# Second-layer outputs moved to VectorE, expansions shared out anew, and a reordered start in a two-layer graph kernel

## The edit

The layer-1 outputs of groups 0 to 6 are computed by VectorE and only stored by GpSimd. GpSimd expands three of sixteen pairs from group 3 on, and one more in group 2. VectorE expands four pairs at the joint, into two buffers that lie where `blk` does. The `near_one` constant is made by ScalarE, as its first operation. For chunks 0 and 1 of group 0 there is no count of zeros; the pieces are checked late (62 late pieces in place of 60). The first `keep` goes ahead of a zero count. The exchange of the maximum has two transposes to one partition and one reduction less in sequence; the scaling of the features reads its factor from `feat` itself. In the last group half 0 is projected eight tiles earlier. The general path, not taken here, is changed too; that part, declarations and changed counts of constants are cut.

```diff
+        with nc.sbuf_tensor("wide_blk", [P, DVE_BUFS, EXP_TILES, SUPER], F32R) as wide_blk:
+            pass
...
+            if isinstance(u, int) and u == 0 and c < SLOTS:
+                return ()
...
-            return (30, 33, 37, 44, 52, 60, 60, 60)[w]
+            return (30, 32, 35, 41, 48, 56, 62, 62)[w]
...
-            return e in ((6, 13) if u < FIRST else (7, 15))
+            return e in ((6, 13, 14) if u == FIRST - 1 else (6, 13) if u < FIRST else (4, 9, 14))
+        def by_dve(u, e):
+            return (u, e) in ((0, 5), (0, 7), (0, 10), (1, 2))
         pool_items = sorted(item(u, e) for u in range(U) for e in range(ITEMS) if by_pool(u, e))
-        act_items = [n for n in range(U * ITEMS) if n not in pool_items]
+        dve_items = sorted(item(u, e) for u in range(U) for e in range(ITEMS) if by_dve(u, e))
+        act_items = [n for n in range(U * ITEMS) if n not in pool_items and n not in dve_items]
...
+            if n in dve_items:
+                return wide_blk[:, dve_items.index(n) % DVE_BUFS]
...
+                m = dve_items.index(n) - DVE_BUFS
+                return dve_items[m] if m >= 0 else None
...
-            pe.wait_ge(smax_col, 2)
-            pe.transpose(tb[0:2, 1, 0:P], smax[:, 0:2], eye[:]).then_inc(smax_T, 1)
+            for n in range(2):
+                pe.wait_ge(smax_col, n + 1)
+                pe.transpose(tb[0:1, 1, n * P:(n + 1) * P], smax[:, n:n + 1], eye[:]).then_inc(smax_T, 1)
             pe.wait_ge(w1T_sb, 1)
             transposes(0, 0)
-            pe.wait_ge(smax_one, 2)
-            pe.matmul(tb[:, 1, P:P + 2], ones, smax1[:, 2:4], start=True, stop=True).then_inc(smax_bc, 1)
+            pe.wait_ge(smax_one, 1)
+            pe.matmul(tb[:, 1, 2 * P:2 * P + 2], ones, smax1[:, 0:2], start=True, stop=True).then_inc(smax_bc, 1)
...
-                        if n in pool_items:
+                        if n in dve_items:
+                            pe.wait_ge(wide_dve, dve_items.index(n) + 1)
...
-            convolve(U - 1, 0, late_turn, half=1)
+            convolve(U - 1, 0, JB // 2, half=1)
             pe.wait_ge(bad_ready, 2)
             pe.matmul(tb[0:1, 2, 0:1], badc[:, 0:1], ones_col[:], start=True, stop=False)
             pe.matmul(tb[0:1, 2, 0:1], badc[:, 1:2], ones_col[:], start=False, stop=True).then_inc(bad_sum, 1)
             project(U - 1, (U - 1) % 2, half=0)
-            convolve(U - 1, late_turn, JB, half=1)
+            convolve(U - 1, JB // 2, JB, half=1)
             project(U - 1, (U - 1) % 2, half=1)
...
+            act.activation(near_one[:], ones_col[:], ACT.Copy, scale=-NEAR_ONE).then_inc(near_set, 1)
...
+            act.wait_ge(near_set, 1)
...
+            row_sum(TILES)
             act.wait_ge(s_prep, 1)
             act.activation(q_col[:], s_col[:, 1, :], ACT.Exp, scale=1.0 - SLOPE).then_inc(exps, 1)
-            act.activation(g_col, s_col[:, 1, :], ACT.Exp, scale=SLOPE).then_inc(exps, 1)
+            act.wait_ge(s_prep, 2)
+            act.activation(feat[:, :, F:F + 1].rearrange("p t o -> p (t o)"), s_col[:, 1, :], ACT.Exp, scale=SLOPE).then_inc(exps, 1)
             act.wait_ge(s1_prep, 1)
             act.activation(r_row[:, 0, :], r_row[:, 0, :], ACT.Exp, scale=-(1.0 - SLOPE)).then_inc(r0_sb, 1)
-            act.wait_ge(s_prep, 2)
...
-            count_zeros(0, 0)
-            for n in range(TILES, LEAD * PPQ):
+            for n in range(TILES + 1, LEAD * PPQ):
                 row_sum(n)
-            count_zeros(0, 1)
...
+                        if u == 0 and q == 0:
+                            keep(u, q)
                         count_zeros(n // PIECES, n // TILES % CH)
-                    keep(u, q)
+                    if u > 0 or q > 0:
+                        keep(u, q)
...
-            for e in range(5, 12):
+            for e in range(5, LATE_Y // EXP_TILES):
                 expand(0, e)
+            for e in range(0, 2):
+                expand(1, e)
             layer0_out(U - 1)
-            for e in range(12, LATE_Y // EXP_TILES):
-                expand(0, e)
-            expand(1, 0)
+            for e in range(2, 5):
+                expand(1, e)
             scale_y(U - 1)
             for u in range(1, FIRST):
-                for e in range(u == 1, LATE_Y // EXP_TILES):
+                for e in range(5 if u == 1 else 0, LATE_Y // EXP_TILES):
...
+            expand(2, 14)
             def layer1_out(w, par):
-                pool.wait_ge(mv_ready, U + w + 1)
-                pool.tensor_scalar(shift[:], mv[:, :, 0], -1.0, 0.0, ALU.mult, ALU.add).then_inc(shift_ready, 1)
-                root(U + w, rstd[:], vpe[:], var_ready, rstd_ready)
-                if w >= 2:
-                    pool.wait_ge(out_st[par], w // 2 * 16)
-                pool.wait_ge(shift_ready, U + w + 1)
-                pool.wait_ge(rstd_ready, U + w + 1)
-                for a in range(TILES):
-                    last = pool.tensor_scalar(blk[:, 2 + par, a * F:(a + 1) * F], x1_sum(w)[:, a, :], shift[:, a:a + 1],
-                                              rstd[:, a:a + 1], ALU.add, ALU.mult)
-                last.then_inc(o_ready, 1)
                 pool.wait_ge(o_ready, w + 1)
                 pool.dma_start(at(out_v, w), blk[:, 2 + par].rearrange("p (a f) -> p a f", f=F)
                                ).then_inc(out_st[par], 16)
-            after_out = [[(4, 7)], [(4, 15)], [(5, 7)], [(5, 15), (6, 7)], [(6, 15), (7, 7)], [(7, 15)], []]
-            expand(FIRST, 7)
-            expand(FIRST, 15)
+            after_root = [[(4, 4)], [(4, 9), (4, 14)], [(5, 4), (5, 9)], [(5, 14), (6, 4), (6, 9)], [(6, 14), (7, 4)], [(7, 9)],
+                          [(7, 14)]]
+            for e in (4, 9, 14):
+                expand(FIRST, e)
             for w in range(U - 1):
+                root(U + w, rstd[:], vpe[:], var_ready, rstd_ready)
                 layer1_out(w, w % 2)
-                for u, e in after_out[w]:
+                for u, e in after_root[w]:
                     expand(u, e)
...
-            dve.memset(near_one[:], -NEAR_ONE).then_inc(const_set, 1)
...
-            dve.wait_ge(smax_T, 1)
-            dve.tensor_reduce(smax1[:, 0:1], tb[0:2, 1, 0:P], AX_X, ALU.max).then_inc(smax_one, 1)
-            dve.wait_ge(smax_one, 1)
-            dve.wait_ge(eye_in, 16)
-            dve.tensor_scalar(smax1[:, 2:4], eye[0:2, 0:2], smax1[:, 0:1], None, ALU.mult).then_inc(smax_one, 1)
+            dve.wait_ge(smax_T, 2)
+            dve.tensor_reduce(smax1[:, 0:2], tb[0:1, 1, 0:2 * P].rearrange("o (k p) -> o k p", k=2), AX_X, ALU.max
+                              ).then_inc(smax_one, 1)
             dve.wait_ge(smax_bc, 1)
-            dve.tensor_copy(smax[:, 2:4], tb[:, 1, P:P + 2]).then_inc(smax_sb, 1)
+            dve.tensor_copy(smax[:, 2:4], tb[:, 1, 2 * P:2 * P + 2]).then_inc(smax_sb, 1)
...
+            dve.tensor_scalar(s_col[:, 0, :], feat[:, :, F], smax[:, 2:3], 0.0, ALU.add, ALU.max).then_inc(s_prep, 1)
             dve.wait_ge(s1_ready, 1)
             dve.tensor_scalar(r_row[:, 0, :], tb[:, 3, :], smax[:, 2:3], 0.0, ALU.add, ALU.max).then_inc(s1_prep, 1)
-            dve.tensor_scalar(s_col[:, 0, :], feat[:, :, F], smax[:, 2:3], 0.0, ALU.add, ALU.max).then_inc(s_prep, 1)
-            dve.wait_ge(const_set, 5)
-            dve.tensor_scalar(bad[:, U * EARLY:U * EARLY + 1], smax[:, 2:3], smax[:, 3:4], SPREAD, ALU.add, ALU.is_gt
-                              ).then_inc(s_prep, 1)
-            dve.wait_ge(s_prep, 3)
-            dve.memset(feat[:, :, F:F + 1], 1.0).then_inc(s_prep, 1)
-            dve.wait_ge(s_prep, 4)
...
+            def spread_check():
+                dve.tensor_scalar(bad[:, U * EARLY:U * EARLY + 1], smax[:, 2:3], smax[:, 3:4], SPREAD, ALU.add, ALU.is_gt
+                                  ).then_inc(bad_spread, 1)
...
-                dve.tensor_tensor(feat[:, 0:SCALED[1], 0:F + 1], feat[:, 0:SCALED[1], 0:F + 1],
-                                  g_col[:, 0:SCALED[1]].rearrange("p (t o) -> p t o", o=1).to_broadcast([P, SCALED[1], F + 1]),
+                dve.wait_ge(exps, 2)
+                dve.tensor_tensor(feat[:, 0:SCALED[1], 0:F], feat[:, 0:SCALED[1], 0:F],
+                                  feat[:, 0:SCALED[1], F:F + 1].to_broadcast([P, SCALED[1], F]),
...
+                        if not prev and q < QPC:
+                            if b == QUAD - 1:
+                                check(0, 1 + q, 0)
+                                if q == 1:
+                                    spread_check()
+                        elif b % 2 == 0 and not (last_super and ahead >= CH):
+                            m = q % QPC * 2 + b // 2
+                            if m < len(dve_early(v, c)):
+                                check(v, c, m)
...
+            def expand(u, e):
+                freed_by = used_by(item(u, e))
+                dve.wait_ge(kept, (u + 1) * QUADS)
+                if freed_by is None:
+                    dve.wait_ge(mm_done, STEPS)
+                else:
```

(141 more changed lines are left out.)

9 lines of the change are left out of this document (1 added, 8 removed).

## The computation

```python
def layer0(h, adj, W, a):
    Wh = h @ W
    s1, s2 = Wh @ a[:128, 0], Wh @ a[128:, 0]
    e = leaky_relu(s1[:, None] + s2[None, :], 0.2)
    e = where(adj > 0, e, -9e15)
    return elu(softmax(e, axis=1) @ Wh)

def layer1(x, adj, W):
    d = sum(adj, axis=1) ** -0.5
    return ((adj * d[:, None] * d[None, :]) @ x) @ W.T

x = layernorm(x + layer0(x, adj, L0_gnn_W, L0_gnn_a))
x = layernorm(x + layer1(x, adj, L1_gnn_W))
```

## Baseline

| quantity | us |
|---|---|
| time, median of 3 runs (lowest, highest) | 427.46 (426.26, 427.48) |
| profiled execution: its own time / its span | 426.7 / 424.8 |
| TensorE (PE) busy over the span | 405.8 |
| VectorE (DVE) busy over the span | 361.3 |
| ScalarE (ACT) busy over the span | 363.3 |
| GpSimd (POOL) busy over the span | 126.3 |
| TensorE busy / VectorE busy, 0 to 23 us | 18.66 / 11.23 |
| the same, 70 to 262 us | 191.94 / 181.81 |
| the same, 285 to 320 us | 32.25 / 24.73 |
| the same, 320 to 370 us | 49.79 / 46.16 |
| the same, 370 to 410 us | 39.18 / 33.04 |
| TensorE idle from 262 to 425 us, waiting for ScalarE's expansions | 2.9 |
| one VectorE late check with its count, about | 1.45 |
| one expansion, ScalarE / GpSimd | 1.045 / 1.05 |

### Its profile

How to read it: one execution, slowest core, us unless ns; L and a number is a source line. 1 busy time by engine, 2 the same in 40 slices (tenths; PEclk the granted TensorE clock), 3 DMA queues, 4 the chain that set the end, 5 groups by cost and what they waited for, 6 DMA issues and landing times.

```text
span 424.8 us, 8688 instructions
## 1 busy us (share of the span) xinstructions
PE 405.8 (96%) x3071; PEld 379.8 (89%) x3071; DVE 361.3 (85%) x721; ACT 363.3 (86%) x635; POOL 126.3 (30%) x132
## 2 busy tenths in 40 slices
PE   8888999999999999999999999998999999999992
PEld 7778999999999999999999999996688787778892
DVE  2697889999999999999999999953999989999823
ACT  2789988999999999999999799569998978987970
POOL 0080002122022022022022023034153149786661
PEclk9969999999999999999999999999999999999998
DMA  8969996989989989979979877028999999998310
GB/s 282 414 211 357 364 311 214 319 244 354 321 238 360 289 261 364 318 229 367 311 229 366 309 246 277 2 96 317 388 373 395 331 356 303 318 340 316 133 52 29
DMA packets 35131, 120.01 MB, mean 283 GB/s; under 512 B 4018, under 2 KB 4692, under 8 KB 34836
## 3 DMA queue, kind: packets, MB, share of 16 engines
q1 hardware_dynamic: 32112, 110.64, 74.5%
q0 software_dynamic: 2496, 8.65, 5.3%
q10 hardware_dynamic: 484, 0.21, 0.2%
HBM read 111.08 MB, written 8.40 MB: 281 GB/s over the span
## 4 chain that ended last, share of the span: by engine, by line
PE 75%; DVE 10%; ACT 8%; issue 4%; POOL 2%; DVEq 0%; ACTq 0%; POOLq 0%
PE acc L935 47%; PE acc L976 17%; PE tb L858 6%; DVE marks L1336 4%; ACT wide L1174 3%; DVE blk L1439 2%; PE acc L870 2%; ACT adj L1045 1%; PE tb L989 1%; POOL blk L1301 1%; PE tb L877 1%; PE tb L848 1%; ACT zmarks L1056 1%; DVE stats L1512 1%; DVE he L1590 1%
## 5 line engine op out<-in xcount | busy, mean ns | idle before, releaser
L935 PE MATMUL acc<-feat,blk 128*128 128x129 f32 x2048 | 242.0, 277 | 1.4 <-DVE blk L1439 1.3
L935 PEld LDWEIGHTS acc<-feat,blk 128*128 128x128 f32 x2048 | 236.0, 193 | 2.3 <-ACT adjT L1099 1.0
L1439 DVE SCALAR_TENSOR_TENSOR blk<-r_row,q_col,tb 128x512 f32<-128x512 f32 x256 | 181.7, 740 | 17.4 <-PE acc L935 10.2
L976 PE MATMUL acc<-wide,y_sb 128*128 128x512 f32 (+1 forms) x552 | 117.7, 371 | 3.0 <-ACT wide L1174 2.9
L1174 ACT CAST wide<-adjT 128x1024 fp32r<-128x1024 uint8 x112 | 109.0, 1045 | 13.1 <-PE acc L976 13.1
L976 PEld LDWEIGHTS acc<-wide,y_sb 128*128 128x128 f32 x552 | 93.4, 189 | 24.1 <-ACT wide L1174 8.5
L1045 ACT ACTIVATE adj<-chunk 128x1024 uint8<-128x1024 f32 x96 | 100.3, 1047 | 0.0
L1106 ACT COPY adjT<-tb 128x512 int32<-128x512 int32 x64 | 36.0, 575 | 24.0 <-DVE blk L1439 24.0
L1336 DVE SCALAR_TENSOR_TENSOR marks<-feat 128x1024 uint8<-128x1024 f32 x36 | 48.7, 1352 | 3.3 <-DMA feat<-in_adj 0.2
L1336 DVE SCALAR_TENSOR_TENSOR marks<-chunk 128x1024 uint8<-128x1024 f32 x36 | 50.7, 1408 | 0.0
L858 PE MATMUL tb<-eye,adj 128*128 128x128 f32 x256 | 38.4, 273 | 1.8 <-ACT adjT L1106 1.5
(11 more groups left out here) (106 smaller groups left out, 261.4 us busy)
## 6 DMA issues: line engine op xcount, KB each, us to landing
chunk<-in_adj SPq DMA_DIRECT2D x128, 512.0 KB, 5.4
feat<-in_adj SPq DMA_DIRECT2D x36, 512.0 KB, 5.7
adj<-in_adj SPq DMA_DIRECT2D x24, 512.0 KB, 5.8
y_scratch<-yp POOLq DMA_DIRECT2D x8, 512.0 KB, 7.8
adjT<-in_x SPq DMA_DIRECT2D x8, 256.0 KB, 5.8
x<-in_x SPq DMA_DIRECT2D x8, 256.0 KB, 6.4
x_scratch<-x POOLq DMA_DIRECT2D x8, 256.0 KB, 2.9
y_sb<-y_scratch SPq DMA_DIRECT2D x1, 2048.0 KB, 7.7
```

The costliest lines, as they stand in the source:

```text
L935: last = pe.matmul(sums[:, a // 2, a % 2, :], blk[:, k % RING, a * P:(a + 1) * P], feat[:, k, 0:F + 1], start=(k == 0 and a % 2 == 0), sto ...
L976: last = pe.matmul(acc[:, bank, rows], y_sb[:, t, part, :], wide_at(n, half)[:, t % group, :], start=(t == 0 and part == 0), stop=(t == JB ...
L1439: dve.scalar_tensor_tensor(blk[:, k % RING, :], r_row[:, par, :], q_col[:, k:k + 1], tb_byte[:, k // QUAD % BANKS, :, k % QUAD], ALU.max, ...
```

## A guess before measuring

TensorE was taken to bound the kernel almost everywhere, with time to win only at start, joint and end: 2.6 + 3.0 + 0.3 + 1.5 - 1.2 = 6.2 us, from 427.5 to 421.3 us, range 417.5 to 425.0.

## Measured

Slower: a run takes 2.4% more time than it did.

The changed kernel took 437.25 us (435.7 to 438.33, 4 runs) beside 426.91 us for the kernel before (4 runs): ratio 1.024, 95% interval 1.0203 to 1.0277. It is 10.3 us slower, where 6.2 us less were forecast. The profiled execution took 437.18 us, its span is 435.3 us.

What follows compares the result with a forecast made beforehand.

Steps and rivals of the forecast that it cites:

- charge of 1.2 us: At the end: two more late checks and 28 outputs on VectorE, some 8 us, lose 1.2 us by lateness or rstd waits.
- strongest way to a slower kernel: Last group: VectorE ends its late checks so late that projection waits for the flag's sums, 429.5 us; slower 0.03.
- sum of 8 us: VectorE's added late work: two checks of 1.45 us and 28 outputs of about 0.18, some 8 us.
- The third expansion on GpSimd: Layer 1: wins nearly nothing, 0.3 us, since TensorE hardly waits from 320 us on.
- The start: Start of the kernel: earlier table load, two zero counts off ScalarE's chain and shorter score-maximum exchange win 2.6 us together.
- The table load: Start: the load of 1.28 us stands in the chain; issued earlier, it gives back about 0.9 us.
- The exchange of the maximum: Start: the shorter exchange of the score maximum wins 0.4 us.
- the third term: Start: two zero counts of 1.15 and 1.04 us leave ScalarE's chain to the first kept group, winning 1.3 us.
- The joint: Between the two layers: VectorE, idle there, makes four expansions and wins back about 3.0 of 3.9 us lost.
- The tail: Last group: projecting half 0 eight tiles earlier, about 1.9 us of matmuls, wins 1.5 us.

## Review

### Why the prediction was wrong

The main cause of the 10.3 us is VectorE's queue in layer 1. It had its late checks, residuals and moments already, and the change put on it the outputs of seven groups, as many waits for rstd (the reciprocal root of the variance, which GpSimd makes) and two more checks. Up to the sums of the flag, which the last group's first projection waits for, it ended at 417.1 us where it had ended at 402.6. Most of this reached TensorE by way of GpSimd, whose expansions stand behind rstd and the store of an output: TensorE waited 12.4 us for them where it had waited 0.8. With the outputs back on GpSimd the sums came at 405.8 us and the kernel took 424.9 us in place of 437.3; with the outputs and the expansions both as before, 421.1. With the late checks cut to half their width, and nothing else changed, it took 418.8; that takes 36 us off VectorE.

**What VectorE's new work costs (the step that failed).** The prediction counted 28 outputs of 0.18 us and two checks of 1.45, some 8 us, and charged 1.2 us of it to the end, for a late last check or a wait for rstd, as VectorE had been busy for 104 of 125 us. That charge of 1.2 us is the term that failed. The prediction also named VectorE's late end, and with it a wait for the flag's sums, as its strongest way to a slower kernel, with 429.5 us, but gave slower 3 chances in 100. That wait is what the runs with the outputs on VectorE show once GpSimd's expansions are as before (7.6 us) or come earlier in its queue (8.0 us), at 431.3 and 433.7 us; in the changed kernel it was only 0.3 us, as TensorE had lost the time ahead of it. It also said that rstd would be late behind GpSimd's expansions, and that did not happen: GpSimd was idle ahead of each of these rstd. No run shows the 429.5 us. Measured against the sum of 8 us:

- The four outputs of a group took 1.12 us together, 0.28 each, so up to the flag's sums six groups cost 6.7 us. No run shows 0.18; the four outputs of the last group, which VectorE computed before too, took 0.34 us each taken singly.
- A wait for rstd came with each: 0.97 us, six times, 5.8 us, nearly five times the whole charge. With two checks in place of one in front of the output VectorE's waits for rstd went from 5.8 to 1.2 us, its last check came 6.6 us earlier, and the kernel took 430.5 us.
- The late checks, without the reads of their counters, were 82.5 us for 60 before and 86.9 for 62 after: 4.4 us, where 2.9 were counted. A check that began during one of GpSimd's casts mostly took 1.86 us rather than 1.23, and 17 checks were longer than 1.6 us where 11 had been.

Together that is 6.7 + 5.8 + 4.4 = 16.9 us. VectorE began its checks 0.9 us earlier and ended its queue 14.5 us later, so 15.4 us of it show. The idle time that the charge of 1.2 us relied on was not there. Before, VectorE's free time in layer 1 was mainly 6.6 us at the joint of the layers, where the four expansions went, then only 2.2 us of waits for loads up to its last check, beside the short gaps between its instructions (98.5 us busy of 108 from 295 to 403 us), and then waits behind the flag's sums (3.2 us for a projection, 4.9 us for the flag), where nothing that the sums wait for can be put. Busy for 104 of 125 us was an average over these three parts. VectorE's waits from 303 to 403 us in the kernel before:

```profile
DVE marks L1336 <- DMA adj<-in_adj: 2.0, 4, 0.7
DVE marks L1336 <- DMA feat<-in_adj: 0.2, 1, 0.2
```

**The third expansion on GpSimd (forecast: 0.3 us won).** It lost time. With the outputs on GpSimd, the third expansion, with the places that the three have in its queue, made the difference from 421.1 to 424.9 us; with the outputs on VectorE, from 431.3 to 437.3 us (ratios to the kernel before 1.012 and 1.024). TensorE had waited for ScalarE's expansions for only 0.2 us past 303 us, so there was nothing to win, and an expansion on GpSimd stands behind a store that waits for VectorE. The waits for GpSimd's expansions were 0.8 us before and 12.4 us after. After the last of them, of 4.1 us, TensorE's granted clock was 0.50, its lower level of 1.2 GHz, from 424 to 436 us, and its last eight matmuls of 256 columns took 1.91 us where eight at full clock had taken 1.11 (these spans include the last one's end). The stretch with its clock, and the two groups of matmuls:

```profile
424.00:436.00 12.00, 5.01 (x20) 0.50 0.11 38
...
402.29 1.11 PE L1005 MATMUL acc<-wide,y_sb 128*128 128x256 f32 x8
...
426.18 1.91 PE L1005 MATMUL acc<-wide,y_sb 128*128 128x256 f32 x8
```

The expansions placed earlier took the waits down to 3.7 us, but the kernel only to 433.7: the flag's sums were then what TensorE waited for, 8.0 us.

**The start (forecast: 2.6 us).** Layer 1 began 2.0 us earlier, so the sum was near, but by luck: two of its three terms were nothing, and the third was larger than forecast. Layer 0's first weighted matmul even came later, at 24.24 us and not at 23.70. The table load (forecast: 0.9 us won) was moved to 2.62 us, under the wait for the first loads:

```profile
2.62 1.28 ACT L1104 ACT_TABLE_LOAD   x1 [2.62 <-issue]
...
5.72 0.58 ACT L1096 COPY adjT<-tb 128x512 f32<-128x512 f32 x1 [1.60 <-PE tb L874]
```

That is the timeline of ScalarE after. Its first copy came at 5.72 us where it had come at 6.57, and still the first feature matmuls began at 7.99 us and not at 7.93: the transposes of the second group of x ran from 6.02 to 7.14 us, before from 5.62 to 6.28, and VectorE's copy of them, with one short copy behind it, ended the wait. Why they were later stays open. The exchange of the maximum (forecast: 0.4) is one operation of VectorE shorter, a multiplication, and showed nothing either: from VectorE's last copy of features to the first row of scores it took 2.67 us before and 2.72 after. That leaves the third term (forecast: 1.3), the first group of layer 0, where ScalarE counts no zeros and keeps the first group earlier: from the first weighted matmul to layer 1 it took 258.8 us and not 261.3, 2.5 us won. No run changed this alone. TensorE had been idle there for 0.66 us from 30 to 35 us and 0.89 us from 35 to 40, and was idle for nothing after the change; and from 20 to 25 and 25 to 30 us its granted clock was 0.91 and 0.74 where it had been 0.66 in both.

**The joint (forecast: 3.0 us).** From the first matmul of layer 1 to the first projections it took 55.6 us before and 53.8 us after: 1.8 us won. The mechanism was right and its size was not. TensorE there now waits 1.0 us for the second and 0.5 us for the third part of y, loads that nothing had waited for before: the earlier matmuls ran into the next limit.

**The tail (forecast: 1.5 us).** It could only be seen once VectorE was out of the way. With outputs and expansions as before, from the projection of group 6 to the end of the span it took 18.2 us and not 20.1: 1.9 us won. In the changed kernel that gain is covered by VectorE's late end. The edit has another side, which no run takes apart: TensorE's wait for the flag's sums stands just ahead of the projection that was moved, so it came eight tiles earlier too, and 32 matmuls stand behind it where 16 did. Where VectorE is late, that should lengthen the end rather than shorten it.

So start, joint and tail are worth 5 us together in that kernel (ratio 0.9877, 95% interval 0.9817 to 0.9936), where 7.1 were forecast, and the outputs on VectorE cost 10.2 us (431.3 against 421.1) and the third expansion 5 to 6 us on top.

### What to carry to other kernels

Before work is given to an engine with "15% idle", look up how much of that idle time lies ahead of the last thing that others wait for; here, past the joint, it was 2 us. When an engine takes over a step whose input another engine makes, count the wait for that input as work of its own queue: here it was as long as the step. Work that stands in a queue behind something late is late as well, however idle the engine looks; GpSimd was busy for 26% of the span and TensorE waited 12.4 us for it.

### What the runs showed of the hardware

One late check was put between a group's variance and its output, so that VectorE would not stand idle while GpSimd made rstd. That check made rstd slower. The timeline of VectorE and GpSimd in the kernel after:

```profile
374.49 1.23 DVE L1360 SCALAR_TENSOR_TENSOR marks<-feat 128x1024 uint8<-128x1024 f32 x1
374.66 1.95 POOL L1257 TENSOR_TENSOR rstd<-vpe,mhalf 128x4 f32<-128x4 f32 x1 [6.48 <-DVE vpe L1550]
...
376.72 1.12 DVE L1638 TENSOR_SCALAR blk<-he,mv,rstd 128x128 f32<-128x128 f32 x4 [0.99 <-POOL rstd L1257]
...
379.08 1.86 DVE L1360 SCALAR_TENSOR_TENSOR marks<-adj 128x1024 uint8<-128x1024 f32 x1
...
379.81 2.03 POOL L1296 CAST wide<-adjT 128x1024 fp32r<-128x1024 uint8 x1
```

GpSimd's power of four elements a partition (`rstd`) took 1.03 us when no check ran, and 1.95 us when a check had begun 0.17 us ahead of it: it ends 1.0 us after the check's counter is read at 375.64 us, as if it had not begun till then. With checks of half the width, and nothing else changed, it took 1.42 us:

```profile
364.24 0.69 DVE L1360 SCALAR_TENSOR_TENSOR marks<-feat 128x512 uint8<-128x512 f32 x1
...
364.41 1.42 POOL L1257 TENSOR_TENSOR rstd<-vpe,mhalf 128x4 f32<-128x4 f32 x1 [1.82 <-DVE vpe L1550]
```

The check is 0.54 us shorter there and the power 0.53. So the filler hid little: VectorE waited 0.99 us behind a check of 1.23 us, and 1.23 us for the seventh group, where no check was left. The other way round, a check that began during a cast took 1.86 us, and a cast that began during a check 2.03 us in place of 1.05. In the kernel before, where the power began just ahead of a check, neither was slowed:

```profile
353.50 1.03 POOL L1222 TENSOR_TENSOR rstd<-vpe,mhalf 128x4 f32<-128x4 f32 x1
...
353.59 1.23 DVE L1336 SCALAR_TENSOR_TENSOR marks<-adj 128x1024 uint8<-128x1024 f32 x1
```

The check takes its piece twice from SBUF, as both of its inputs. By the Trainium skill ("SBUF — State Buffer", section "Who interferes with whom") a VectorE instruction with two SBUF inputs contends with a GpSimd instruction that reads SBUF, and the one that starts first keeps the other out for its whole length. By that rule, the trace agrees where the check or a cast came first (1.95, 2.03 and 1.86 us); it does not where the power came first, as a check that began 0.09 us behind it took its usual 1.23 us. The Trainium skill's "Perfetto Trace Analysis" (section "Optimizing Scalar/DVE Operations") warns that moving operations between these two engines might not help, because they share a port. Here the move cost 10.2 us, and the shared port is only part of it: the outputs by themselves took 6.7 us of VectorE's queue.
